# Contracting the spread of the routing weights over 128 rows in place of 64

## The chip, the cores and the metric

The kernel runs on all 8 cores of one Trainium2 chip. Each core computes one of eight batch elements, with no exchange between cores. The metric is the device time in microseconds of the slowest core; the number shown for the kernel before is the median of three runs.

## What is computed

For each batch element there are 256 tokens of 128 features. The program adds to them the result of a cross-attention over 1601 context rows (16 heads of 64), and then the result of a feed-forward layer made of a shared part and a mixture of 16 experts, of which each token takes two. The routing is what the change is about:

```python
logits = jnp.einsum('btc,ec->bte', x, router_w)
top_vals, top_idx = jax.lax.top_k(logits, TOP_K)          # TOP_K = 2
gates = jax.nn.sigmoid(top_vals)
w_full = jnp.zeros((N, E), dtype=x.dtype).at[jnp.arange(N)[:, None], sel].add(gw)
h = jax.nn.silu(gate) * up                                # for every token and expert
out_all = jnp.einsum('neh,ehc->nec', h, down_w)
moe = jnp.einsum('ne,nec->nc', w_full, out_all)
```

Every token goes through all 16 experts, and `w_full` (256 x 16, two entries per row not zero) weighs the results. The kernel applies the weight to the hidden values, ahead of the down projection.

## The kernel before

The program is written engine by engine, each with its own list of instructions and explicit semaphores; nothing reorders it. Most products are made of three matmuls (`split_product`, lines 985 to 989): each fp32 operand is held as a high part and a low part in fp32r, and low x high, high x high and high x low are accumulated.

The attention stage runs over 8 pairs of heads, each over 15 tiles of keys (`scores`, ScalarE's exponentials, a low part by GpSimd on line 468, `values`). It fills the time to about 270 us. In the last pair but one, at its last tile, VectorE prepares the routing: line 876 makes `pattern` from the identity (1 where the partition is e or 32 + e), and line 878 casts it into the 16 matrices of `spreader`, one per expert, each with `W2` = 64 partitions and 128 columns. They lie in the memory of `wk_all`, which is free by then. Behind these casts in VectorE's list come `output` of that pair and the four `latent_shift` steps (lines 756 to 771) of the last pair, for which TensorE waits before the scores of tile 13 of 15.

Then both halves of the tokens are normalised, transposed (line 1197) and multiplied with the router's weights (line 1201). VectorE picks the top two of 16 logits, turns them into gates with GpSimd's help, and writes them into `weight` (128 tokens x 2 halves x `W2` columns, cleared early by GpSimd on line 432), once at column 0 and once at column 32 (line 923). TensorE transposes `weight` (line 1239, through line 982) into `misc` with `W2` output partitions. ScalarE copies this to `weight_t` in fp32r (line 673), which is the high part; VectorE then replaces partitions 32 and up by the low part (line 946). So `weight_t` is `W2` x 256 with the weight of expert e in high part at partition e and in low part at 32 + e, and zeros elsewhere.

The last stage goes over 18 units: 2 of the shared part (unit 0 and 1) and 16 experts. For one unit u:

- `gate_up(u)` on TensorE: six matmuls 128x256 into bank u % 3 of `score`
- silu on ScalarE (line 657), `multiply(u)` on VectorE (line 931)
- `spread(u)` on TensorE for the experts (line 1224): one matmul that contracts `spreader` of the expert with `weight_t`, and so brings the weights of all 256 tokens for this expert to all 128 partitions of `o_ps`, bank u % 2
- `weigh(u)` on VectorE (line 939): product x spread weights; a high part by ScalarE (line 666), a low part by GpSimd (line 491)
- `down(u)` on TensorE: three matmuls that accumulate over all units in one bank of `misc`

TensorE's list interleaves them by hand: in the step of unit u stand `gate_up(u + 5)`, `spread(u + 4)`, `down(u)`. Ahead of the steps the first five `gate_up` are issued, with the transposes of `weight` behind the third and `spread` of units 2 and 3 behind the fourth. VectorE's list in step u is `multiply(u + 5)`, `weigh(u + 4)`, and in steps 0, 2, 4 and 6 also the low part of a late unit's weights, 128x384 (line 833). `spread(u)` waits for `hidden_done` of `weigh(u - 2)`, `gate_up(u)` for `product_done` of `multiply(u - 3)`, `down(u)` for `low_done` of unit u. After the last `down`, ScalarE copies the sum (line 683), TensorE transposes it back, VectorE adds it (line 962) and the result is stored.

Of the kernel before, what the change touches and what calls it, by code (L numbers as in the profile page):

```python
# [18 lines left out]
F32 = mybir.dt.float32  # L19
# [6 lines left out]
P = 128  # L26
CORES, SX, D = 8, 256, 128
# [13 lines left out]
E, HE, SD = 16, 128, 256  # L41
# [20 lines left out]
READY = 2 * BATCH  # L62
IDLE_SPLITS = 4
LATE_STEPS = [2 * i for i in range(UNITS - READY - IDLE_SPLITS)]
W2 = 64
CTX_HALVES = [(LATS, LATS + FULL // 2), (LATS + FULL // 2, KT)]
ACT_ROWS = [range(LATS, LATS + 3), range(KT - 4, KT)]
DVE_ROWS = [range(LATS + 3, LATS + FULL // 2), range(LATS + FULL // 2, KT - 4)]
# [74 lines left out]
def build(nc, a, out):  # L143
    ctx = ExitStack()
    with ctx:
# [3 lines left out]
        def sb(name, shape, dt=F32):  # L149
            return ctx.enter_context(nc.sbuf_tensor(name, shape, dt))  # L150

        def ps(name, shape):
            return ctx.enter_context(nc.psum_tensor(name, shape, F32))
# [43 lines left out]
        wk_all = sb("wk_all", [P, 2, 2, PAIRS, D], F32R)  # L197
# [43 lines left out]
        picked = [sb(f"picked{i}", [P, QT, E]) for i in range(2)]  # L241
        weight = sb("weight", [P, QT, W2])
        weight_t = sb("weight_t", [W2, SX], F32R)
        pattern = sb("pattern", [W2, E])
        warm = sb("warm", [1, 1])
        spreader = wk_all[0:W2].rearrange("p s h t d -> p (s h t) d")[:, 0:E, :]

        buffers = m_all[:].rearrange("p (s t) d -> p s (t d)", t=SX // D)
        gated, product = buffers[:, 0:2], buffers[:, 2:4]
# [7 lines left out]
        misc = ps("misc", [P, MB, 512])  # L257
# [237 lines left out]
        def _(act):  # L495
# [173 lines left out]
            for u in range(LAG):  # L669
                silu(u)  # L670
                if u == 1:
                    act.wait_ge(filled[i], n)
                    nc.scalar.activation(weight_t[:], misc[0:W2, i, 0:SX], ACT.Copy).then_inc(weights_high, 1)
                if u < HIGH_LEAD:
# [11 lines left out]
        def _(dve):  # L686
            link = [0]

            def chain(ins):

                link[0] += 1
                ins.then_inc(dve_order, 1)
                dve.wait_ge(dve_order, link[0])
# [107 lines left out]
            for h, (lo, hi) in enumerate(CTX_HALVES):  # L801
# [5 lines left out]
                if h == 0:  # L807
                    nc.vector.memset(rows_in[:, lo:hi, 0:1], 1.0)
                    i, n = TURNS.taken(("lat",))
# [37 lines left out]
            for p in range(PAIRS):  # L847
                at = slot_uses(p)
                for k in range(KT + 1):
# [23 lines left out]
                    if p == PAIRS - 2 and k == KT - 1:  # L873


                        chain(nc.vector.tensor_tensor(pattern[:], ident[0:W2, 0:E], ident[0:W2, 32:32 + E], ALU.add))
                        for e in range(E):
# [24 lines left out]
            i, n = TURNS.turn(("logits",))  # L902
# [23 lines left out]
            def multiply(u):  # L926
                dve.wait_ge(gated_done, u + 1)
                if u >= SHARED + 2:
                    dve.wait_ge(hidden_done, u - SHARED - 1)
                dst = hidden[:, u % RH, :] if u < SHARED else product[:, u % 2, :]  # L930
                nc.vector.tensor_tensor(dst, gated[:, u % 2, :], score[:, u % SBANKS, SX:W2H], ALU.mult).then_inc(product_done, 1)

            def weigh(u):

                dve.wait_ge(product_done, u + 1)
                dve.wait_ge(spread_done, u - SHARED + 1)
                if u >= RH:
                    dve.wait_ge(low_done, u - RH + 1)
                nc.vector.tensor_tensor(hidden[:, u % RH, :], product[:, u % 2, :], o_ps[:, u % 2, 0:SX], ALU.mult).then_inc(hidden_done, 1)

            for u in range(LAG):
                multiply(u)
                if u == 1:
                    i, n = TURNS.turn(("wt",))
                    dve.wait_ge(weights_high, 1)
                    nc.vector.tensor_tensor(weight_t[32:W2, :], misc[32:W2, i, 0:SX], weight_t[32:W2, :].bitcast(F32),
                                            ALU.subtract).then_inc(emptied[i], 1)
                if SHARED <= u < LAG - 1:
                    weigh(u)
# [9 lines left out]
            i, n = TURNS.turn(("back",))  # L959
# [5 lines left out]
        def _(pe):  # L965
# [68 lines left out]
            def weigh(p, s):  # L1034

                written(("q", p))
                for c, (first, _) in enumerate(KEY_PAIRS):
                    if p == first and s == 0:
                        written(("wk", 1, c))

                def emit(m):
                    for h in range(2):
                        c = slice(SX * h, SX * h + SX)
                        mm(m[:, c], wk[s][h][:, p, :], q_hi[:, c], start=True, stop=False)
                        ins = mm(m[:, c], wk[s][h][:, p, :], q_lo[:, c], start=False, stop=True)
                    return ins
                use(("g", p, s), emit)
# [118 lines left out]
            for _, _, j in FIRST_MAX:  # L1166
                if j < 4:

                    pe.wait_ge(cols_high, min(j + 2, COL_CHUNKS))
                maxima(0, j)  # L1170
                if j % 2 == 1:
                    value_weights(j // 2)
# [118 lines left out]
```

## Time and profile before

| | us |
|---|---|
| median of 3 runs | 321.88 |
| lowest, highest run | 319.27, 322.28 |
| span of the profiled execution, slowest core (core 3) | 313.6 |
| spans of the eight cores | 310.0 to 313.6 |
| TensorE matmul busy | 282.6 (90%) |
| VectorE busy | 219.6 (70%) |
| ScalarE busy | 200.6 (64%) |
| GpSimd busy | 195.3 (62%) |

The profiled execution is listed with its span alone, from the first to the last instruction; the times of runs count in addition what lies around the instructions, and the median is 8.3 us above this span. In the chain of work that ended last, 62% of the span is TensorE's, 23% VectorE's, 6% ScalarE's.

A timeline row gives the start, the duration, the engine, the line and the operation, `out<-in`, then the shape. For a matmul, 64*128 or 128*128 is rows contracted by output partitions, and 128x256 the size of what streams through or comes out. Matmuls overlap in the pipeline, so their durations (0.28 us) exceed the distance from one start to the next; the distance is what a matmul costs in a full stream. "idle before" and the arrow say how long the engine had nothing to do and which instruction released it. PEclk in a window is the clock that TensorE was granted, as a share of 2.4 GHz.

### The profile page before, as it was taken

What the parts mean: (1) busy time and instruction counts of PE and PEld (TensorE: products, weight loads), DVE (VectorE), ACT (ScalarE), POOL (GpSimd) and SP (SyncE); (2) the same over time, 40 slices, a digit from 0 to 9 for tenths busy, and PEclk for the clock granted to TensorE, in tenths of its full rate; (3) what the DMA queues carried; (4) which work ended last, traced back from release to release, by engine and by line L of the source; (5) the groups of instructions that cost most, each with busy time, mean ns of one, the idle gap of its engine ahead of it and who ended that gap; (6) DMA issues with size and microseconds to landing.
All of it is one profiled execution on the core that took longest, in us unless ns stands there. A gap on an engine that the chain in (4) does not pass through costs nothing.

```text
span 313.6 us, 4380 instructions; the slowest of 8 cores (310.0 to 313.6 us)
## 1 busy us (share of the span) xinstructions
PE 282.6 (90%) x1413; PEld 227.0 (72%) x1413; DVE 219.6 (70%) x443; ACT 200.6 (64%) x408; POOL 195.3 (62%) x203
## 2 busy tenths in 40 slices
PE   1289899999999999989999997999999999759995
PEld 1277577778878887768778775887786887558883
DVE  3676447956783687878876975498669997376652
ACT  2685596587568658845784586457755777835442
POOL 3468486456567765655686677367847988364443
PEclk9999999999999999999999999799999999978999
DMA  8600620000000000000000003000000000000000
GB/s 176 215 2 0 247 81 0 0 2 0 2 0 1 2 1 0 2 0 0 0 3 1 0 2 125 0 1 2 0 0 3 0 0 2 1 0 0 3 0 18
DMA packets 2405, 7.01 MB, mean 22 GB/s; under 512 B 525, under 2 KB 1230, under 8 KB 2254
## 3 DMA queue, kind: packets, MB, share of 16 engines
q1 hardware_dynamic: 1950, 6.60, 6.7%
q8 instruction: 11, 0.18, 0.2%
q10 hardware_dynamic: 432, 0.13, 0.2%
q14 instruction: 12, 0.10, 0.1%
HBM read 6.60 MB, written 0.13 MB: 21 GB/s over the span
## 4 chain that ended last, share of the span: by engine, by line
PE 62%; DVE 23%; ACT 6%; DMA 4%; issue 2%; POOL 1%; ACTq 0%; POOLq 0%; DVEq 0%
DVE part_max L743 10%; PE score L987 8%; PE score L989 7%; PE score L988 7%; PE o_ps L987 6%; PE o_ps L989 6%; PE o_ps L988 6%; PE misc L1058 4%; DVE shifted L765 3%; DVE first_split L833 3%; DMA early<-in_wq_t 3%; PE misc L1121 2%; PE misc L1120 2%; PE misc L987 2%; DMA early<-in_units 2%
## 5 line engine op out<-in xcount | busy, mean ns | idle before, releaser
L468 POOL TENSOR_TENSOR p_lo<-p,p_hi 128x512 fp32r<-128x512 f32 (+1 forms) x118 | 155.5, 1324 | 76.9 <-ACT p_hi L545 63.6
L544 ACT ACTIVATE p<-score 128x512 f32<-128x512 f32 (+1 forms) x120 | 72.1, 601 | 73.3 <-PE score L989 72.3
L743 DVE TENSOR_REDUCE part_max<-misc 128x1 f32<-128x464 f32 (+1 forms) x128 | 75.7, 630 | 13.0 <-PE misc L1058 12.2
L545 ACT ACTIVATE p_hi<-score 128x512 fp32r<-128x512 f32 (+1 forms) x120 | 71.6, 596 | 0.0
L987 PE MATMUL o_ps<-p_hi,keys_split 128*128 128x512 f32 (+1 forms) x120 | 48.9, 408 | 0.0
L987 PE MATMUL score<-g_hi,keys_split 128*128 128x512 f32 (+1 forms) x120 | 47.9, 399 | 1.0 <-DVE g_hi L754 1.0
L989 PE MATMUL o_ps<-p_lo,keys_split 128*128 128x512 f32 (+1 forms) x120 | 47.6, 397 | 0.0
L989 PE MATMUL score<-g_lo,keys_split 128*128 128x512 f32 (+1 forms) x120 | 47.6, 397 | 0.0
L988 PE MATMUL o_ps<-p_hi,keys_split 128*128 128x512 f32 (+1 forms) x120 | 47.5, 396 | 0.0
L988 PE MATMUL score<-g_hi,keys_split 128*128 128x512 f32 (+1 forms) x120 | 47.4, 395 | 0.0
L1058 PE MATMUL misc<-keys_split,g_hi 128*128 128x464 f32 x96 | 34.3, 415 | 0.0
L987 PEld LDWEIGHTS score<-g_hi,keys_split 128*128 128x128 f32 (+1 forms) x120 | 22.2, 185 | 6.9 <-issue 1.5
L989 PEld LDWEIGHTS score<-g_lo,keys_split 128*128 128x128 f32 (+1 forms) x120 | 22.3, 186 | 6.1
L989 PEld LDWEIGHTS o_ps<-p_lo,keys_split 128*128 128x128 f32 (+1 forms) x120 | 22.7, 189 | 5.3
L988 PEld LDWEIGHTS score<-g_hi,keys_split 128*128 128x128 f32 (+1 forms) x120 | 22.3, 186 | 5.7
L987 PEld LDWEIGHTS o_ps<-p_hi,keys_split 128*128 128x128 f32 (+1 forms) x120 | 22.7, 190 | 3.0 <-POOL p_lo L468 0.4
L988 PEld LDWEIGHTS o_ps<-p_hi,keys_split 128*128 128x128 f32 (+1 forms) x120 | 22.8, 190 | 2.8 <-issue 0.2
L718 DVE TENSOR_TENSOR q_lo<-misc,q_hi 64x256 fp32r<-64x256 f32 x32 | 13.5, 422 | 14.3 <-ACT q_hi L509 14.0
L1058 PEld LDWEIGHTS misc<-keys_split,g_hi 128*128 128x128 f32 x96 | 18.2, 193 | 6.4 <-issue 1.4
L491 POOL TENSOR_TENSOR p_lo<-p,p_hi 128x256 fp32r<-128x256 f32 x18 | 13.2, 734 | 15.1 <-ACT p_hi L666 15.1
L718 DVE TENSOR_TENSOR g_lo<-misc,g_hi 128x512 fp32r<-128x512 f32 x16 | 10.4, 686 | 13.5 <-ACT g_hi L509 13.5
L657 ACT ACTIVATE m_all<-score 128x256 f32<-128x256 f32 x18 | 6.7, 380 | 13.1 <-PE score L989 13.1
(196 smaller groups left out, 486.3 us busy)
## 6 DMA issues: line engine op xcount, KB each, us to landing
early<-in_units SPq DMA_DIRECT2D x2, 960.0 KB, 5.6
early<-in_units SPq DMA_DIRECT2D x1, 1536.0 KB, 8.1
early<-in_ctx SPq DMA_DIRECT2D x2, 384.0 KB, 5.2
early<-in_wv SPq DMA_DIRECT2D x1, 512.0 KB, 7.0
early<-in_wo_t SPq DMA_DIRECT2D x1, 512.0 KB, 9.5
early<-in_wk_t SPq DMA_DIRECT2D x1, 448.0 KB, 10.2
early<-in_wq_t SPq DMA_DIRECT2D x1, 448.0 KB, 10.5
x_in<-in_x SPq DMA_DIRECT2D x1, 128.0 KB, 2.9
```

Source lines behind the costliest of these rows:

```text
L468: nc.gpsimd.tensor_tensor(p_lo[0:k, n % RP, :], p32[0:k, n % R32, :], p_hi[0:k, n % RP, :].bitcast(F32), ALU.subtract).then_inc(lows_done, 1)
L491: nc.gpsimd.tensor_tensor(hidden_lo[:, u % RH, :], hidden[:, u % RH, :], hidden_hi[:, u % RH, :].bitcast(F32), ALU.subtract).then_inc(low_ ...
L544: nc.scalar.activation(p32[0:k, n % R32, :], score[0:k, n % SBANKS, :], ACT.Exp)
L545: nc.scalar.activation(p_hi[0:k, n % RP, :], score[0:k, n % SBANKS, :], ACT.Exp).then_inc(exps_done, 1)
L718: ins = nc.vector.tensor_tensor(dst, src, hi.bitcast(F32), ALU.subtract)
L743: nc.vector.tensor_reduce(part_max[:, j // 4, j % 4:j % 4 + 1], misc[:, i, 0:width], AX.X, ALU.max).then_inc(emptied[i], 1)
L765: ins = nc.vector.tensor_tensor(shifted[:], row.bitcast(F32), hi.bitcast(F32), ALU.add)
L833: nc.vector.tensor_tensor(w_lo(u), w_raw(u), w_hi(u).bitcast(F32), ALU.subtract).then_inc(units_split, 1)
L987: mm(dst, lo, x_hi, start=start, stop=False)
L988: mm(dst, hi, x_hi, start=False, stop=False)
L989: return mm(dst, hi, x_lo, start=False, stop=stop)
L1058: return mm(m[:, 0:MAXW], lhs(0), cols_hi[:, SX + MAXW * c:SX + MAXW * (c + 1)], start=True, stop=True)
```

## The change

`W2` goes from 64 to 128, and `spreader`, `weight`, `weight_t` and `pattern` grow with it. The added rows are zero in `spreader` and in `weight_t`. Line 946 would cover partitions 32 to 127 and is held to 32 to 63 by the new slice `LOWS`. The order of instructions and their waits stay as they were on all engines; the sizes that differ are those of the two transposes of `weight` (128 output partitions in place of 64), `spread`, the memset of `weight`, ScalarE's copy to `weight_t`, `pattern` and the 16 casts.

```diff
--- before.py
+++ after.py
@@ -62,7 +62,8 @@
 READY = 2 * BATCH
 IDLE_SPLITS = 4
 LATE_STEPS = [2 * i for i in range(UNITS - READY - IDLE_SPLITS)]
-W2 = 64
+W2 = P
+LOWS = slice(32, 64)
 CTX_HALVES = [(LATS, LATS + FULL // 2), (LATS + FULL // 2, KT)]
 ACT_ROWS = [range(LATS, LATS + 3), range(KT - 4, KT)]
 DVE_ROWS = [range(LATS + 3, LATS + FULL // 2), range(LATS + FULL // 2, KT - 4)]
@@ -243,7 +244,7 @@
         weight_t = sb("weight_t", [W2, SX], F32R)
         pattern = sb("pattern", [W2, E])
         warm = sb("warm", [1, 1])
-        spreader = wk_all[0:W2].rearrange("p s h t d -> p (s h t) d")[:, 0:E, :]
+        spreader = wk_all[:].rearrange("p s h t d -> p (s h t) d")[:, 0:E, :]
 
         buffers = m_all[:].rearrange("p (s t) d -> p s (t d)", t=SX // D)
         gated, product = buffers[:, 0:2], buffers[:, 2:4]
@@ -943,7 +944,7 @@
                 if u == 1:
                     i, n = TURNS.turn(("wt",))
                     dve.wait_ge(weights_high, 1)
-                    nc.vector.tensor_tensor(weight_t[32:W2, :], misc[32:W2, i, 0:SX], weight_t[32:W2, :].bitcast(F32),
+                    nc.vector.tensor_tensor(weight_t[LOWS, :], misc[LOWS, i, 0:SX], weight_t[LOWS, :].bitcast(F32),
                                             ALU.subtract).then_inc(emptied[i], 1)
                 if SHARED <= u < LAG - 1:
                     weigh(u)
```

## Rows read from the trace of the kernel before

**Rows 1.** Span and mean granted TensorE clock of two cores.
```profile
core 0: 310.0 us, clock 0.989
...
core 3: 313.6 us, clock 0.981
```

**Rows 2.** Timeline of TensorE, one step (start us, us, engine, line, operation, tiles).
```profile
302.80 0.38 PE L1224 MATMUL o_ps<-weight_t,wk_all 64*128 64x256 f32 x1
303.12 0.39 PE L987 MATMUL misc<-p_hi,keys_split 128*128 128x256 f32 x1
303.34 0.28 PE L988 MATMUL misc<-p_hi,keys_split 128*128 128x256 f32 x1
...
304.17 0.28 PE L989 MATMUL score<-y_lo,keys_split 128*128 128x256 f32 x1
304.38 0.38 PE L1224 MATMUL o_ps<-weight_t,wk_all 64*128 64x256 f32 x1
```

**Rows 3.** Twelve steps: window (busy PE, PEld, DVE, ACT, POOL; clock), then groups in it.
```profile
286.96:305.95 18.99, 18.99 (x121) 15.80 (x121) 12.59 (x31) 8.39 (x24) 8.94 (x13) 1.00 0.00 1
...
L491 POOL TENSOR_TENSOR p_lo<-p,p_hi 128x256 fp32r<-128x256 f32 x13 | 9.6, 735 | 11.2 <-ACT p_hi L666 11.2
L931 DVE TENSOR_TENSOR m_all<-m_all,score 128x256 f32<-128x256 f32 x14 | 5.8, 419 | 6.8 <-ACT m_all L657 6.6
...
L833 DVE TENSOR_TENSOR keys_split<-early,keys_split 128x384 fp32r<-128x384 f32 x4 | 3.3, 814 | 0.0
```

**Rows 4.** First spreads: timeline of TensorE and VectorE, TensorE window (busy, clock, DMA).
```profile
283.37 0.56 PE L987 MATMUL score<-y_hi,first_split 128*128 128x256 f32 x1
283.73 0.41 PE L988 MATMUL score<-y_hi,first_split 128*128 128x256 f32 x1
...
284.58 0.41 PE L989 MATMUL score<-y_lo,first_split 128*128 128x256 f32 x1
284.93 0.50 PE L1224 MATMUL o_ps<-weight_t,wk_all 64*128 64x256 f32 x2
...
285.58 0.28 PE L988 MATMUL score<-y_hi,first_split 128*128 128x256 f32 x1
...
284.16 0.42 DVE L946 TENSOR_TENSOR weight_t<-misc,weight_t 32x256 fp32r<-32x256 f32 x1 [0.71 <-ACT weight_t L673]
...
285.00:285.50 0.50, 0.50 (x3) 1.00 0.00 0
```

**Rows 5.** Timeline behind the last `gate_up`, VectorE and GpSimd.
```profile
306.47 0.42 DVE L931 TENSOR_TENSOR m_all<-m_all,score 128x256 f32<-128x256 f32 x1 [0.82 <-ACT m_all L657]
...
307.75 1.43 POOL L491 TENSOR_TENSOR p_lo<-p,p_hi 128x256 fp32r<-128x256 f32 x2 [0.20 <-ACT p_hi L666]
```

**Rows 6.** Timeline of GpSimd near the memset of `weight`.
```profile
18.05 0.20 POOL L432 MEMSET weight<- 128x128 f32 x1
...
19.78 2.10 POOL L438 TENSOR_TENSOR wq_lo<-early,wq_hi 128x896 fp32r<-128x896 f32 x1 [1.50 <-DVE wq_hi L825]
```

**Rows 7.** VectorE around the `spreader` casts: groups by form, then timeline, TensorE last.
```profile
L878 DVE CAST wk_all<-pattern 64x128 fp32r<-64x128 f32 x16 | 8.8, 620 | 0.0
...
L833 DVE TENSOR_TENSOR first_split<-early,first_split 128x384 fp32r<-128x384 f32 x1 | 1.6, 1560 | 0.0
...
L769 DVE CAST g_hi<-shifted 1x512 fp32r<-1x512 f32 x1 | 1.4, 1404 | 0.0
...
262.65 1.67 DVE L771 TENSOR_TENSOR g_lo<-shifted,g_hi 1x512 fp32r<-1x512 f32 x1
...
265.46 0.40 PE L987 MATMUL score<-g_hi,keys_split 128*128 128x512 f32 x1
```

**Rows 8.** Timeline of VectorE around one L833.
```profile
294.48 0.83 DVE L833 TENSOR_TENSOR keys_split<-early,keys_split 128x384 fp32r<-128x384 f32 x1
295.39 0.42 DVE L931 TENSOR_TENSOR m_all<-m_all,score 128x256 f32<-128x256 f32 x1
295.73 0.41 DVE L939 TENSOR_TENSOR p<-m_all,o_ps 128x256 f32<-128x256 f32 x1
```

## Prediction

> **What bounds the kernel now.** I read the cores first. The slowest spans 313.6 us, the quickest 310.0, and the slow one has the lower mean clock (0.981 against 0.989) [rows 1]. Times count the slowest core, and 3.6 us between cores that run the same program says how far luck with the clock can carry a result.
>
> The change touches the attention stages only in preparations, so the next view is TensorE's timeline in the expert stage. One step there is ten matmuls of 128x256: six of `gate_up` into `score`, one `spread` into `o_ps` (L1224, the only one marked 64*128), three of `down` into `misc`. From the L988 at 303.34 to the L989 at 304.17 there are seven intervals in 0.83 us, 0.1186 us each, and this run crosses from `misc` to `score` and over a semaphore wait of `gate_up` without a longer interval. Around the L1224 it is different: 0.21 us before it, 0.32 to the L987 behind it, 0.22 to 0.23 from that L987 to the L988 [rows 2]. These three intervals sum to 0.75 us where plain ones would be 0.36. So each lone `spread` costs about 0.40 us beyond its own slot.
>
> Twelve such periods fill the window from 286.96 to 305.95: 18.99 us, 1.583 each, TensorE busy throughout at clock 1.00, while GpSimd and VectorE wait there (11.2 us idle before L491, 6.8 before L931) [rows 3]. TensorE is therefore the bound of this stage, and the excess lies on the path.
>
> **The change part by part.** No instruction is added, removed or moved, and no wait is changed. Only sizes are.
>
> *The spread matmul, 64 to 128 rows.* The trace has no 128-row `spread`. The nearest rows are its neighbours: same output of 128x256, same type, 128 rows, 0.1186 us apart [rows 2]. That is the lower end of its price. The upper end is that it keeps the whole 0.52 us (0.1186 + 0.40) it has now. I take the lower end, since the neighbours differ from it in nothing but the operands and the `hidden_done` wait, whose signal comes from a `weigh` more than a step earlier. A step then lasts 10 x 0.1186 = 1.186 us, and 1.583 - 1.186 = 0.397 goes. The last `gate_up` (unit 17) is issued in the step before the L1224 at 305.95, so twelve lone spreads stand ahead of it: 12 x 0.397 = 4.76 us.
>
> The Trainium skill, "TensorEngine Tiling (Array Packing)", section "Tiling Modes", says that a change of tiling mode drains the array. The rows agree in kind: time is lost on both sides of the only 64-row instruction. "TensorE: Matmul & The Clock Gate", section "Single matmul latency", puts a matmul that cannot hide its ends at 166 ns over its columns; two such ends per spread would be an estimate of 12 x 0.33 = 4.0 us, against 4.76 by the rows.
>
> *The pair of spreads and the transposes ahead of it.* TensorE runs at its lower level (1.2 GHz) until about 285: from 283.73 to 284.58 four intervals of 0.21 us. The window from 285.0 shows 1.00 (2.4 GHz) [rows 4]. The two transposes of `weight` produce 64 output partitions now and 128 after. Behind them the L987 to L988 interval is 0.36 us (283.37 to 283.73) where 0.21 is usual: 0.15 goes. That makes TensorE ready for the first spread at 284.58 - 0.15 + 0.21 = 284.64, just behind the VectorE subtraction into `weight_t` that ends at 284.16 + 0.42 = 284.58. Now it starts at 284.93. The two spreads and the first `gate_up` matmul at the old level then put the L987 at 284.64 + 3 x 0.21 = 285.27 less what the clock has risen by then, and the L988 at 285.25 to 285.4, against 285.58 now [rows 4]. I take 0.3 us (bounds 0.15 and 0.4).
>
> *After the last `gate_up`.* From there the end is set by single tiles passed along: `multiply` 17 at 306.47, `weigh` 16 behind it, its copy on ScalarE, the low parts of units 16 and 17 on GpSimd from 307.75 (1.43 us for two), the last `down` [rows 5]. None of them waits for a spread (`weigh` 17 does, but GpSimd is still on unit 16). The saving on spreads 16 and 17 is worth nothing, and this tail moves forward whole.
>
> *What stays hidden.* GpSimd's memset of `weight` doubles, 0.20 to at most 0.4 us; GpSimd then idles 1.50 us before `wq_lo` [rows 6]. That idle time covers it; uncovered it would cost 0.2. ScalarE's copy to `weight_t` and VectorE's 16 casts into `spreader` cover twice the partitions with the same elements in each. For these the rows [rows 7] say that partitions are free: a cast of one partition x 512 takes 1.40 us and a subtraction of 128 x 384 1.56, both slowed by GpSimd working beside them. If it were not so, see the third rival.
>
> *What is late next.* With 1.186 us a step VectorE must do two `multiply`, two `weigh` and, in the first steps, one L833 in 2.37 us. From the rows: 0.91 from an L833 to the next `multiply`, 0.34 on to the `weigh`, and as much again from a `weigh` to what follows: 0.91 + 4 x 0.34 = 2.3 us [rows 8]. It just fits. GpSimd needs 0.735 a step. A late VectorE is felt at `spread(u+6)`, which waits for `weigh(u+4)`: by these durations there is some 0.6 us in hand behind an L833.
>
> Sum: 4.76 + 0.3 + 0 = 5.06 us off the profiled execution, 313.6 to 308.5. Its own total time is not listed; the median of the three runs, 321.88, lies 8.3 above its span, and I take this distance as fixed: 316.8 us.
>
> **Rivals.**
>
> 1. *VectorE becomes the bound in the first eight steps.* L833 takes 0.81 us in the mean there [rows 3], but the same subtraction takes 1.56 us in the attention stage, where GpSimd works beside it [rows 7]. Denser steps raise GpSimd's share from 0.735/1.583 to 0.735/1.186, 46% to 62%. At 1.56, VectorE needs 2.3 + 0.7 = 3.0 us for two steps, 0.65 more than TensorE; four times is 2.6, less the 0.6 in hand, 2.0 lost. Saving 3.1, time 318.8. Against it: the overlap grows only by a third, and 1.0 us for L833 would still fit within the margin.
>
> 2. *The excess belongs to the waits or to the bank, not to the 64 rows.* `spread` and `down` each wait for a semaphore and change banks. Then padding changes nothing but the 0.15 at the transposes: 321.7. Against it: `gate_up` waits and changes banks too without an excess, and the widened transposes show one without an L1224 near. In the same direction points the Trainium skill, "TensorEngine Tiling (Array Packing)", section "Overview": a contraction of 64 rows or fewer underuses the full array, and row tiling is the remedy. But no row here shows two 64-row tiles at work together, so there is nothing that padding gives up.
>
> 3. *Slower: the spreader casts grow with their partitions.* Place: VectorE from 249.12, 16 casts, 8.8 us busy [rows 7]. Behind them in VectorE's queue stand the last pair's `latent_shift` steps, which end at 262.65 + 1.67 = 264.32, and TensorE needs them for the scores at 265.46 [rows 7]: 1.14 us in hand. If a cast takes twice as long, 8.8 - 1.1 = 7.7 us are lost and 5.06 gained: 324.5. It decides against the change once the casts grow by over 6.2 us (0.39 each). Against it: the one-partition row above, as long as the 128-partition ones.
>
> **How the numbers follow.** Forecast 0.78, rival one 0.12, rival two 0.06, rival three 0.04. The predicted time is 316.8. A comparison of this kernel tells about 1% (3.2 us) from no change, so the line for faster is 318.66. The forecast lies below it, rival one half of the time: 0.78 + 0.06 = 0.84 faster; the other half of rival one and rival two give 0.12 for no change; rival three 0.04 for slower. The range: below, the fastest run before was 319.27, and less 5.06 that is 314.2, as if every core ran like core 0. Above it takes in rival one, 319.1. It leaves out rivals two and three and a little at each edge.
>
> **What would show it.** Right: the spreads marked 128*128, 0.12 us from their neighbours on both sides; steps of 1.19 us; about 14.2 us for the twelve periods that take 18.99 now; the interval behind the transposes of `weight` back at 0.21; the time from the last `gate_up` to the end unchanged. Rival one: TensorE gaps in the steps with an L833, released by VectorE, and L833 over 1.2 us. Rival two: 128-row spreads with the old intervals. Rival three: L878 over 1 us in the mean and TensorE idle near 265. The prediction is wrong if the step stays above 1.3 us, or if it shrinks and the span does not.

## The result, and the profile after

| | before | after |
|---|---|---|
| median, us | 320.98 (4 runs, 319.27 to 322.28) | 316.76 (4 runs, 316.32 to 318.05) |
| ratio after/before, 95% interval | | 0.9869 [0.9831, 0.9907] |
| span of the profiled execution, slowest core | 313.6 (core 3) | 316.3 (core 4) |

The kernel is faster by 1.3%, by 4.2 us in the medians (3.0 to 5.4 by the interval). The prediction said 316.8. But the spans in the table's last row go the other way: the profiled execution of after is 2.7 us *longer* than that of before. Whoever compares the two pages alone reads a loss. So the first view is again the one of the cores.

Span and mean granted clock of the cores, after:

```profile
core 0: 306.6 us, clock 0.987
...
core 4: 316.3 us, clock 0.982
...
core 7: 307.7 us, clock 0.983
```

Five cores (core 0, 2, 3, 5 and 7) span 306.6 to 309.7 us, some 4 us below the 310.0 to 313.6 of before [rows 1]; cores 1, 4 and 6 are late, with 311.9 to 316.3. The mean clock doesn't give them away (core 7: 0.983 and 307.7; core 4: 0.982 and 316.3). So the change is read on landmarks inside each core, and the late cores are a question of their own, taken up in the experiments. The landmarks are the second transpose of `y`, the first pair of spreads, the first lone spread, the thirteenth, and the end. Medians over the eight cores of one profiled execution, in us:

| | before | after | difference |
|---|---|---|---|
| second transpose of `y` to the first pair of spreads | 7.27 | 7.25 | -0.02 |
| the pair to the first lone spread | 2.02 | 1.73 | -0.29 |
| first lone spread to the 13th (12 periods) | 18.94 | 14.38 | -4.56 |
| the 13th to the end | 7.59 | 7.69 | +0.10 |
| second transpose of `y` to the end | 35.80 | 31.03 | -4.78 |

The next view is the timeline of TensorE in one step of after, on core 4, to be laid beside [rows 2]:

```profile
302.55 0.29 PE L990 MATMUL score<-y_lo,keys_split 128*128 128x256 f32 x1
302.68 0.28 PE L1225 MATMUL o_ps<-weight_t,wk_all 128*128 128x256 f32 x1
302.79 0.28 PE L988 MATMUL misc<-p_hi,first_split 128*128 128x256 f32 x1
302.91 0.28 PE L989 MATMUL misc<-p_hi,first_split 128*128 128x256 f32 x1
...
303.86 0.28 PE L1225 MATMUL o_ps<-weight_t,wk_all 128*128 128x256 f32 x1
```

The spread is marked 128*128 and cannot be told from its neighbours: 0.13 us before it, 0.11 to the next, 0.12 on. From one L1225 to the next are 302.68 to 303.86, 1.18 us where it was 1.58.

The twelve periods as a window (busy time of PE, PEld, DVE, ACT, POOL; granted clock; DMA), and the groups in it, for [rows 3]:

```profile
294.22:308.59 14.37, 14.37 (x122) 14.25 (x121) 12.72 (x31) 9.18 (x25) 9.08 (x13) 1.00 0.01 2
```

```profile
L492 POOL TENSOR_TENSOR p_lo<-p,p_hi 128x256 fp32r<-128x256 f32 x13 | 9.8, 756 | 6.2 <-ACT p_hi L667 6.2
L932 DVE TENSOR_TENSOR m_all<-m_all,score 128x256 f32<-128x256 f32 x14 | 5.7, 416 | 2.4 <-ACT m_all L658 2.0
...
L834 DVE TENSOR_TENSOR keys_split<-early,keys_split 128x384 fp32r<-128x384 f32 x4 | 3.5, 875 | 0.0
```

TensorE is still busy throughout at clock 1.00. VectorE does the same 31 instructions, but its idle time before `multiply` has gone from 6.8 to 2.4 us and it is now busy for 12.72 of 14.37. The L834 that rival one feared takes 0.875 us in place of 0.814, not 1.56.

The head of the stage, for [rows 4], and the one place where the steps are not clean:

```profile
290.97 0.59 PE L983 MATMUL misc<-ident,weight 128*128 128x128 f32 x2
291.25 0.43 PE L988 MATMUL score<-y_hi,first_split 128*128 128x256 f32 x1
291.52 0.28 PE L989 MATMUL score<-y_hi,first_split 128*128 128x256 f32 x1
...
292.49 0.50 PE L1225 MATMUL o_ps<-weight_t,wk_all 128*128 128x256 f32 x2 [0.23 <-DVE weight_t L947]
...
294.57 0.28 PE L990 MATMUL misc<-p_lo,first_split 128*128 128x256 f32 x1
294.80 0.36 PE L988 MATMUL score<-y_hi,first_split 128*128 128x256 f32 x1
294.99 0.28 PE L989 MATMUL score<-y_hi,first_split 128*128 128x256 f32 x1
```

The interval behind the transposes is 0.27 us here where it was 0.36 on core 3 of before, but the wider transposes did not shorten it. The granted clock rises within it: it is 0.50 in the window 290.00 to 291.25 and 1.00 from 291.52 on. Core 2 of after, whose clock is still 0.50 there (window 283.29 to 284.50), has the same 128-partition transposes and keeps the 0.36:

```profile
283.01 0.63 PE L983 MATMUL misc<-ident,weight 128*128 128x128 f32 x2
283.29 0.56 PE L988 MATMUL score<-y_hi,first_split 128*128 128x256 f32 x1
283.65 0.41 PE L989 MATMUL score<-y_hi,first_split 128*128 128x256 f32 x1
...
284.50 0.41 PE L990 MATMUL score<-y_lo,first_split 128*128 128x256 f32 x1
284.72 0.56 PE L1225 MATMUL o_ps<-weight_t,wk_all 128*128 128x256 f32 x2
```

What did shrink on such a core is the interval ahead of the pair: 0.22 us (284.50 to 284.72) where core 3 of before has 0.35 (284.58 to 284.93 [rows 4]). The wait of 0.23 us for the low part of the weights (L947) is not new either: it stands on the cores whose clock rises some 6 us behind the second transpose of `y`, on core 0 of before as well (0.22 us, released by L946).

In the first period two intervals are long, 0.23 and 0.19 in place of 0.12, together 0.18 us; the other eleven have none. The `gate_up` of unit 6 at 294.80 waits there for `multiply` of unit 3, which VectorE ends at 294.23 + 0.42 = 294.65:

```profile
294.23 0.42 DVE L932 TENSOR_TENSOR m_all<-m_all,score 128x256 f32<-128x256 f32 x1 [0.76 <-ACT m_all L658]
```

The end, for [rows 5]:

```profile
309.21 0.42 DVE L932 TENSOR_TENSOR m_all<-m_all,score 128x256 f32<-128x256 f32 x1 [0.42 <-ACT m_all L658]
...
310.49 1.42 POOL L492 TENSOR_TENSOR p_lo<-p,p_hi 128x256 fp32r<-128x256 f32 x2 [0.19 <-ACT p_hi L667]
```

From the last `multiply` to GpSimd's last pair are 1.28 us as before, and that pair takes 1.42 (1.43). The tail moved forward nearly whole; from the 13th spread to the end it is 7.69 us against 7.59.

The casts, for [rows 7], over 128 partitions now:

```profile
L879 DVE CAST wk_all<-pattern 128x128 fp32r<-128x128 f32 x16 | 8.8, 624 | 0.0
```

624 ns for 620: twice the partitions are free for VectorE.

### The profile page after: what moved, and what is told of

It is laid out like the page before. It is cut to its first block, busy times and chain, and to the rows that moved or that the text cites. A ratio compares the mean times of both kernels' runs of the same rounds, so it can differ in the third digit from the quotient of the medians.

```text
span 316.3 us, 4380 instructions; the slowest of 8 cores (306.6 to 316.3 us)
## 1 busy us (share of the span) xinstructions
PE 283.6 (90%) x1413; PEld 230.1 (73%) x1413; DVE 220.3 (70%) x443; ACT 201.2 (64%) x408; POOL 195.9 (62%) x203
## 4 chain that ended last, share of the span: by engine, by line
PE 62%; DVE 23%; ACT 6%; DMA 4%; issue 2%; POOL 1%; ACTq 0%; POOLq 0%; DVEq 0%
DVE part_max L744 10%; PE score L988 7%; PE score L990 7%; PE score L989 7%; PE o_ps L988 6%; PE o_ps L990 6%; PE o_ps L989 6%; PE misc L1059 5%; DVE shifted L766 3%; DMA early<-in_wq_t 3%; DVE first_split L834 3%; PE misc L1122 2%; PE misc L1121 2%; PE o_ps L1010 2%; DVE first_split L839 2%
## 5 line engine op out<-in xcount | busy, mean ns | idle before, releaser
L1059 PE MATMUL misc<-keys_split,g_hi 128*128 128x464 f32 x96 | 36.4, 438 | 0.0
L989 PEld LDWEIGHTS score<-g_hi,keys_split 128*128 128x128 f32 (+1 forms) x120 | 22.3, 186 | 5.7
L1059 PEld LDWEIGHTS misc<-keys_split,g_hi 128*128 128x128 f32 x96 | 19.0, 202 | 7.3 <-issue 3.0
L719 DVE TENSOR_TENSOR q_lo<-misc,q_hi 64x256 fp32r<-64x256 f32 x32 | 13.5, 422 | 14.3 <-ACT q_hi L510 14.0
L719 DVE TENSOR_TENSOR g_lo<-misc,g_hi 128x512 fp32r<-128x512 f32 x16 | 10.4, 686 | 13.5 <-ACT g_hi L510 13.5
L834 DVE TENSOR_TENSOR first_split<-early,first_split 128x384 fp32r<-128x384 f32 x10 | 14.7, 1468 | 0.3
## 6 DMA issues: line engine op xcount, KB each, us to landing
early<-in_wk_t SPq DMA_DIRECT2D x1, 448.0 KB, 11.2
```

Of the source, the lines that this page charges most:

```text
L719: ins = nc.vector.tensor_tensor(dst, src, hi.bitcast(F32), ALU.subtract)
L834: nc.vector.tensor_tensor(w_lo(u), w_raw(u), w_hi(u).bitcast(F32), ALU.subtract).then_inc(units_split, 1)
L989: mm(dst, hi, x_hi, start=False, stop=False)
L1059: return mm(m[:, 0:MAXW], lhs(0), cols_hi[:, SX + MAXW * c:SX + MAXW * (c + 1)], start=True, stop=True)
```

## The experiments

Unless it is said otherwise, the numbers are medians over the eight cores, between the landmarks above. The 12 periods and the tail repeat within some 0.1 us from one execution to the next, where the times of whole runs do not. The section ahead of the first pair hangs on where the clock rises: on single cores of the same kernel it is 6.4 to 7.3 us. e4, e5, e7 and e8 were executed once each. Every ratio below is to the kernel before, in runs of the same job.

### Which part of the change carries the gain

*e1*: the spread contracts 128 rows, the transposes of `weight` stay at 64.

```diff
-        weight_t = sb("weight_t", [W2, SX], F32R)
-        pattern = sb("pattern", [W2, E])
+        weight_t = sb("weight_t", [P, SX], F32R)
+        pattern = sb("pattern", [P, E])
...
-        spreader = wk_all[0:W2].rearrange(...)
+        spreader = wk_all[:].rearrange(...)
...
+            nc.gpsimd.memset(weight_t[:].bitcast(F32), 0.0)
...
-                    nc.scalar.activation(weight_t[:], misc[0:W2, i, 0:SX], ACT.Copy).then_inc(weights_high, 1)
+                    nc.scalar.activation(weight_t[0:W2, :], misc[0:W2, i, 0:SX], ACT.Copy).then_inc(weights_high, 1)
...
```

> Only the contraction of the 16 spreads is widened to 128 rows; weight and its two transposes keep 64 columns and 64 output partitions. Mode theory (time is lost whenever a 64-row matmul stands between 128-row ones): the twelve periods from the first lone spread on take 14.4 us as after the change (18.99 before), and from the second transpose of y to the end 31.1 us, at most 0.2 more (36.1 before). Rival (a good part of the gain comes from the widened transposes and what they feed): the second figure stays above 32.

Measured: 12 periods 14.33 us, the pair to the first lone spread 1.72, to the end 30.98; median of the runs 315.6, ratio 0.991 [0.9872, 0.9947]. TensorE on core 1:

```profile
282.25 0.63 PE L983 MATMUL misc<-ident,weight 128*64 128x128 f32 x2
282.53 0.56 PE L988 MATMUL score<-y_hi,first_split 128*128 128x256 f32 x1
282.89 0.36 PE L989 MATMUL score<-y_hi,first_split 128*128 128x256 f32 x1
```

The interval behind the 64-partition transposes is 0.36 us, as it is behind the 128-partition ones on core 2 of after. *e2* is the reverse: `weight` and its transposes at 128, the spread still contracts 64.

```diff
-        weight = sb("weight", [P, QT, W2])
-        weight_t = sb("weight_t", [W2, SX], F32R)
+        weight = sb("weight", [P, QT, P])
+        weight_t = sb("weight_t", [P, SX], F32R)
...
-                mm(o_ps[...], spreader[:, u - SHARED, :], weight_t[:], ...)
+                mm(o_ps[...], spreader[:, u - SHARED, :], weight_t[0:W2, :], ...)
...
-            use(("wt",), lambda m: turned(lambda t: weight[:, t, :], QT)(m[0:W2]))
+            use(("wt",), lambda m: turned(lambda t: weight[:, t, :], QT)(m))
```

> Only weight and its transposes are widened to 128 output partitions; the spreads contract 64 rows. Mode theory: twelve periods 19.0 us, and the interval behind the transposes falls from 0.36 to 0.21 us, so the time from the second transpose of y to the end is 35.9 to 36.1 us. Rival (the transposes carry part of the gain): under 35.5 us.

Measured: 12 periods 18.94, to the end 35.77 against 35.80 of before; ratio 1.0052 [1.0, 1.0103]. The expected fall of the interval behind the transposes to 0.21 did not come: on core 3, at the lower clock, it is 0.36 (283.25 to 283.61), and ahead of the spreads stand 0.35 us as before. So the rows of the spread carry all of the gain, the -0.29 of the pair's section too. By the landmarks e1 is the same kernel as after.

### Which row count is enough, and what is being paid

*e3* pads to 96 rows.

```diff
-W2 = P
+W2 = 96
```

> The changed kernel with W2 = 96. Mode theory with a mode chosen by size (64 rows fit in half the array, 96 need all of it): the spreads show as 128 rows and the twelve periods take 14.4 us, as with 128. Rival (anything that differs from the neighbours' 128 rows loses time): 19.0 us.

Measured: 12 periods 14.32, to the end 30.93, ratio 0.9939 [0.9881, 0.9998]. The tile's view on core 1 has the instruction as `96*128 96x256`:

```profile
L1225 PE MATMUL o_ps<-weight_t,wk_all x2: 281/284/286, 298.4 to 299.6; 96*128 96x256 f32 x2
```

96 rows stream like 128; of the three counts tried (64, 96 and 128) only 64 pays. *e4* asks whether it is a price per matmul or per change between shapes. The kernel before, with each lone spread issued twice in a row:

```diff
+                mm(o_ps[:, u % 2, 0:SX], spreader[:, u - SHARED, :], weight_t[:], start=True, stop=True)
                 mm(o_ps[:, u % 2, 0:SX], spreader[:, u - SHARED, :], weight_t[:], start=True, stop=True).then_inc(...)
```

> The kernel before, each spread issued twice in a row into the same bank (the same result). Mode theory: the second one of a pair is in the mode already and costs a plain 0.12 us, so the twelve periods take 19.0 + 12 x 0.12 = 20.4 us. Rival (each 64-row matmul costs 0.52 us by itself): 19.0 + 12 x 0.52 = 25.2 us.

Measured: 12 periods 20.29, that is (20.29 - 18.94)/12 = 0.113 us for each second spread. The rows of core 1:

```profile
287.05 0.28 PE L989 MATMUL score<-y_lo,first_split 128*128 128x256 f32 x1
287.26 0.39 PE L1224 MATMUL o_ps<-weight_t,wk_all 64*128 64x256 f32 x1
287.49 0.28 PE L1225 MATMUL o_ps<-weight_t,wk_all 64*128 64x256 f32 x1
287.69 0.38 PE L987 MATMUL misc<-p_hi,first_split 128*128 128x256 f32 x1
287.92 0.28 PE L988 MATMUL misc<-p_hi,first_split 128*128 128x256 f32 x1
```

Between the first and the last row are 0.21 + 0.23 + 0.20 + 0.23 = 0.87 us for four intervals; with one spread it is 0.75 to 0.76 for three [rows 2]. The excess of 0.40 us is paid once for going from 128 rows to 64 and back; another 64-row matmul inside costs only its columns. The Trainium skill, "TensorEngine Tiling (Array Packing)", section "Tiling Modes", has this as a drain of the array when the tiling mode changes. By that rule the trace agrees, in that 0.40 us go with the change there and back and not with the second matmul; that it is a drain, no row shows. *e5* is the control, the same doubling on the kernel after:

> The changed kernel, each spread issued twice. A 128-row spread costs 0.12 us: twelve periods 14.4 + 12 x 0.12 = 15.8 us. If VectorE were the real bound of the changed kernel in these steps, the added work would partly hide: under 15.0 us.

Measured: 15.45, 1.07 more than 14.38. All eight cores read 15.45; if the 0.18 us of the first period are gone here, which the equal figures suggest, each extra one costs (1.07 + 0.18)/12 = 0.104 us, close to the 0.113 of e4. 64 rows or 128, the second spread costs about its columns. It does not hide behind VectorE, so VectorE was not the bound of after by itself.

*e6* tries to keep 64 rows and pay half as often, with two spreads issued together at every second step:

```diff
-                if u + LAG - 1 < UNITS:
-                    spread(u + LAG - 1)
+                if u % 2 == 0:
+                    for v in (u + LAG - 1, u + LAG):
+                        if v < UNITS:
+                            spread(v)
```

> The kernel before, 64 rows, with the spreads of two units issued side by side in every second step, so that six groups stand ahead of the last gate_up in place of twelve. Mode theory: 6 x 0.40 = 2.4 us less from the second transpose of y to the end, 33.7 us. Rival (each 64-row matmul costs 0.52 us by itself, from its waits or its start): 36.1 us as before.

Measured: to the end 34.66, 1.15 less than before and not the 2.4 less expected; median 318.18, ratio 0.9975 [0.9887, 1.0064], no change clear of noise. The rows of core 3 show why (TensorE, then VectorE):

```profile
290.43 0.28 PE L989 MATMUL score<-y_lo,first_split 128*128 128x256 f32 x1
290.63 0.67 PE L1224 MATMUL o_ps<-weight_t,wk_all 64*128 64x256 f32 x2
291.23 0.39 PE L987 MATMUL misc<-p_hi,first_split 128*128 128x256 f32 x1
291.46 0.28 PE L988 MATMUL misc<-p_hi,first_split 128*128 128x256 f32 x1
```

```profile
290.45 0.41 DVE L939 TENSOR_TENSOR p<-m_all,o_ps 128x256 f32<-128x256 f32 x1
```

The pair takes 0.20 + 0.60 + 0.23 = 1.03 us for what would be 4 x 0.1186 = 0.47, an excess of 0.56 per pair. The second spread of a pair needs the bank that this `weigh` reads until 290.86, so part of the 0.16 over 0.40 is that wait. The halving of the switches fits e4, but the experiment mixes it with a new wait, and as a measure of the switch it is inconclusive.

### How much cover there was

*e7* is rival three made real: before, with the 16 casts done twice.

```diff
                         for e in range(E):
                             ins = nc.vector.tensor_copy(spreader[:, e, :], pattern[:, e:e + 1].to_broadcast([W2, P]))
+                        chain(ins)
+                        for e in range(E):
+                            ins = nc.vector.tensor_copy(spreader[:, e, :], pattern[:, e:e + 1].to_broadcast([W2, P]))
```

> The kernel before with the 16 spreader casts issued twice. The prediction's third rival reckoned 1.14 us in hand behind the casts: 8.8 - 1.1 = 7.7 us later at the scores of the last tile but one, so the second transpose of y comes near 285 us on a core that has it at 277.5. Rival (VectorE has more in hand there): under 3 us later.

Measured, the group of the added casts (L881; the first 16 read 8.8 us, 620 ns, as in [rows 7]) and two timeline rows of core 4:

```profile
L881 DVE CAST wk_all<-pattern 64x128 fp32r<-64x128 f32 x16 | 3.4, 283 | 0.0
```

```profile
264.39 0.68 DVE L771 TENSOR_TENSOR g_lo<-shifted,g_hi 1x512 fp32r<-1x512 f32 x1
...
265.21 0.47 PE L990 MATMUL score<-g_hi,keys_split 128*128 128x512 f32 x1 [2.59 <-DVE g_lo L771]
```

The place is as the rival had it: TensorE idles 2.6 us before these scores on all eight cores, released by L771. The size was not: the second pass took 3.4 us, not 8.8. From the first cast to the end of L771 it was 15.20 us before and is 18.96 now, 3.76 more; to the scores it was 16.34 and is 19.10, 2.76 more. The difference, 1.0 us, is what there was in hand, against the 1.14 read from the trace. Why one and the same cast takes 620 ns in one pass and 283 in the next was not settled: GpSimd was busy for 88% of the first pass and for 69% of the second.

*e8* asks how far after is from rival one: the low part of the late weights (L834) is computed twice in each of the four steps, on the kernel after.

```diff
+                    v = READY + late
+                    chain(nc.vector.tensor_tensor(w_lo(v), w_raw(v), w_hi(v).bitcast(F32), ALU.subtract))
-                    unit_low(READY + late)
+                    unit_low(v)
```

> The changed kernel with the four low parts of late units (128x384 on VectorE) issued twice, 0.9 us more each. If VectorE just fits into the steps, as reckoned, with some 0.6 us in hand, the twelve periods grow from 14.4 by 4 x 0.9 - 0.6 = 3.0 us less what the gaps give back, to 16.5 to 17.4. Rival (VectorE has ample time there): 14.4 to 14.8.

Measured: 12 periods 17.99, 3.6 more, for 3.9 us more on VectorE: on core 0 the four added ones take 0.874 each, and the four that were there 0.977 in place of 0.875. One of TensorE's spreads on core 1 (their group has 2.6 us of idle time, all released by L940):

```profile
292.66 0.39 PE L1227 MATMUL o_ps<-weight_t,wk_all 128*128 128x256 f32 x1 [0.74 <-DVE p L940]
```

TensorE waits for `weigh` at the spread, where the prediction put it. But only 0.3 us of 3.9 was absorbed, in the whole eight steps. The margin is not 0.6 us behind each L834: it is used up by the first one, since nothing restores it. VectorE's pace is read from one L834 to the next of these rows of core 1, with the added instruction between (now L960, 0.91 and 0.03 behind it):

```profile
287.61 0.98 DVE L834 TENSOR_TENSOR keys_split<-early,keys_split 128x384 fp32r<-128x384 f32 x1
...
290.02 0.91 DVE L960 TENSOR_TENSOR keys_split<-early,keys_split 128x384 fp32r<-128x384 f32 x1
290.96 0.98 DVE L834 TENSOR_TENSOR keys_split<-early,keys_split 128x384 fp32r<-128x384 f32 x1
```

3.35 us for two steps, less the 0.94 of the addition, are 2.41; with L834 at the 0.875 of after it would be 2.31 (an estimate from these rows), against TensorE's 2.37. In the kernel after, VectorE and TensorE are nearly level in these eight steps.

### What makes a core late

After, run again beside the two kernels below:

> The changed kernel once more, beside the two that follow. From the second transpose of y to the end 31.05 us on most cores, 4.8 less than before; the spans of single cores fall into a group near 307 and one near 314, and the time is the longest span plus 1.8 us, so 315 to 317.

Measured: to the end 31.06; median 316.22 of 4 runs, three of them 316.1 to 316.6 and one 310.5. In that one no core was late (306.7 to 308.7). In every run of every kernel whose spans are listed, the time is the longest span plus 1.7 to 1.9 us (318.05 with 316.3; 316.53 with 314.7). So a late core decides the result, by 6 us.

Core 4 and core 0 of the profiled execution of after differ early. A 64x128 matmul of the first keys (groups between 20 and 50 us, core 4 first, then core 0):

```profile
L1007 PE MATMUL o_ps<-early 64*128 64x128 f32 x16 | 4.1, 437 | 0.0
```

```profile
L1007 PE MATMUL o_ps<-early 64*128 64x128 f32 x16 | 2.6, 307 | 0.0
```

On the late cores 1, 4 and 6 its group reads 437 ns, on the others 285 to 307. The intervals between 256-column matmuls tell the same. TensorE's timeline on core 4, and a window there (columns as above):

```profile
19.18 0.58 PE L1045 MATMUL misc<-q_hi,wk_all 128*128 128x256 f32 x1 [1.31 <-DVE q_lo L719]
...
19.77 0.41 PE L1045 MATMUL misc<-q_hi,wk_all 128*128 128x256 f32 x1
19.98 0.41 PE L1046 MATMUL misc<-q_lo,wk_all 128*128 128x256 f32 x1
```

```profile
20.00:24.00 4.00, 4.00 (x17) 3.47 (x17) 2.76 (x6) 3.20 (x8) 2.42 (x2) 1.00 0.02 4
```

0.21 us per matmul is the pace of the lower level in [rows 4], although the clock column reads 1.00. The column reads 1.00 there because the trace holds no record of the clock yet: its first one, a rise to 1.00, comes at 38.8 us on core 4, 36.9 on core 1 and 36.7 on core 6, and at 20.9 to 22.3 us on the five others. The pace changes with it: on core 4 a 256-column matmul takes 0.22 us at 37.73 and 0.12 at 40.83. From the first L1045 to the first scores of the attention are 24.6 to 24.7 us on the late cores and 17.7 to 18.3 on the others. So the late rise is worth 6.2 to 7 us; the rest of core 4's lateness stands ahead of it, where its `t2k` is at TensorE at 13.12 us and core 0's at 11.34.

Why the clock of one core rises at 22 us and that of another at 39 is not shown. Ahead of it TensorE works with gaps on all of them: core 4 has 5.42, 6.58, 1.38 and 1.31 us, core 0 6.18, 4.05, 1.38 and 1.31, and cores 1 and 6, also late, have only 3.2 us where core 4 has 6.58.

*e9* fills these gaps with transposes of the identity into a bank that nobody reads until it is overwritten (40 of them: 16, 14, 5 and 5 at four waits in the first 20 us). They change no result.

```diff
+            def warm_up(n):
+                for _ in range(n):
+                    nc.tensor.transpose(score[:, SBANKS - 1, 0:P], ident[:], ident[:])
             pe.wait_ge(consts_done, 1)
+            warm_up(16)
...
+            warm_up(14)
             pe.wait_ge(t2k_done, 1)
             keys(1, 0)
```

> The changed kernel with 40 transposes of the identity into an unused bank, placed where TensorE waits in the first 18 us (16, 14, 5, 5). Clock theory (the cores that end 6 to 8 us late are those on which TensorE stays at its lower level up to about 38 us, because it idled before): L1007 takes 0.27 us on all cores, no core ends above 310 by this cause, and the slowest core is 4 to 7 us quicker than in the changed kernel, 309 to 313. Rival (the late cores come from something else, such as when the loads arrive): the group of late cores stays and the time is 315 to 317, or more by what the transposes delay.

Measured: median 309.75 us, with runs of 308.28, 309.42, 310.08 and one of 334.91 in which cores 0 and 1 had a clock of 0.80; the ratio, 0.9652 [0.9583, 0.972], is without that one. In the profiled execution the spans are 304.2 to 306.5, no core is late, L1007 takes 279 to 285 ns on all eight, and the first rise of the clock is recorded at 5.0 to 10.8 us. The `t2k` matmul starts at 10.5 to 12.5 us, where it is 11.2 to 13.5 in after and 10.4 to 12.3 in before, so when the loads arrive explains about 1 us at most. *e10* adds 20 and 8 such transposes at the two waits for the normalised halves near 270 us:

```diff
             for t in range(QT):
+                warm_up((20, 8)[t])
                 pe.wait_ge(normed, t + 1)
```

> The kernel above with 28 more such transposes where TensorE waits for the normalised tokens ahead of the router (20 and 8). Clock theory: TensorE stays at 2.4 GHz into the first gate_up matmuls, and the time from the second transpose of y to the first spread falls from 7.27 to about 6.35 us, as on the few cores that were at the higher level there by themselves; 0.9 us less than the kernel above. Rival (that stretch hangs on VectorE and GpSimd): 7.1 to 7.3 us and no gain, or a loss if the transposes delay the tokens.

Measured: 308.23 (307.76 to 308.85), ratio 0.9599 [0.9548, 0.9651]. The time from the second transpose of `y` to the first spread falls from 7.28 to 6.03 us, and to the end from 31.15 to 30.13. Core 0:

```profile
269.20 2.35 PE L1147 MATMUL score<-ident 128*128 128x128 f32 x20
272.07 0.33 PE L1207 MATMUL misc<-ident,y 128*128 128x128 f32 x1 [0.53 <-DVE y L892]
...
275.15 0.28 PE L989 MATMUL score<-y_hi,first_split 128*128 128x256 f32 x1
275.27 0.28 PE L990 MATMUL score<-y_lo,first_split 128*128 128x256 f32 x1
...
279.57 0.50 PE L1234 MATMUL o_ps<-weight_t,wk_all 128*128 128x256 f32 x2 [0.59 <-DVE weight_t L947]
```

The first `gate_up` matmuls are 0.115 us apart, at 2.4 GHz, where they were 0.21 at 1.2 [rows 4]. Only 1.25 us come of it, since TensorE then waits for `weight` and `weight_t` (0.59 us here), and 0.2 of them are lost again in the twelve periods, which take 14.52. This is the fastest version of the study.

*e11* puts the same 68 transposes on the kernel before, to see whether the two gains add.

> The kernel before, 64 rows, with the same 68 transposes as the version with both places filled. It takes the late cores out of the comparison. If the change is worth 4.8 us whatever the clock does at the start, this kernel takes 308.2 + 4.8 = 313.0 us, and the second transpose of y to the end 30.1 + 4.8 = 34.9 us. Rival (part of the measured gain came from which cores happened to be late): under 311.5 us. The twelve periods take 18.94 us in either case.

Measured: 318.49, not the 313.0 expected, with the kernel before at 321.79 beside it; but cores 4 to 7 had a clock of 0.94 to 0.97 in all six runs, so the total says little, and whether the two gains add up in it stays open. On cores 0 to 3 the median span is 309.5 against e10's 304.3, and from the second transpose of `y` to the end it is 34.57 against 30.13, with 12 periods of 18.94. L1006 is at its short duration on all cores. So padding is worth 4.4 us between the landmarks, after a filled start, as it was worth 4.8 without.

## Why the prediction came out, and where it was wrong

**The bound and the mechanism: right.** TensorE bound this stage, and 0.40 us per lone 64-row spread was on the path. e1 and e2 assign all of the gain to the rows of the spread. e4 shows what the prediction had left open: the price belongs to the change of shape, once each way, and not to the matmul.

**4.76 us for twelve periods: 4.56.** On core 3's window, 18.99 less 4.76 is 14.23; after has 14.37. The missing 0.14 is the stall of the first period, for `multiply` of unit 3. The Trainium skill's figure ("TensorE: Matmul & The Clock Gate", "Single matmul latency") had given an estimate of 4.0; the rows were nearer.

**0.3 us at the head, of it 0.15 from the transposes: near in total, wrong in its parts.** The step that failed is the 0.36 us of the interval behind them "where 0.21 is usual: 0.15 goes". It is 0.36 behind 128-partition transposes too (core 2 of after, core 3 of e2), so nothing goes there, and e1 without them is as fast. What goes instead on a core like core 3, with the lower clock until the pair, is 0.13 ahead of the pair and 0.28 behind it: both belong to the spreads' own change of shape, which this part of the sum left out. The medians over the cores shrink by 0.31.

**Nothing from the tail, nothing from memset, copy and casts: right, within 0.1 us.** The tail lost 0.1. The casts take 624 ns for 620. The sum was 5.06 and the landmarks give 4.78. Cores with the clock at the same place come nearer: core 3 of before has 36.04 to the end and core 2 of after 31.05, 4.99 less.

**"8.3 above its span, and I take this distance as fixed": wrong.** It is 1.7 to 1.9 us, in every run. The profiled execution of before had no late core (its first clock records are at 20.0 to 22.1 us on all eight) and would count some 315.4, an estimate from 313.6 + 1.8; the 321.88 of the median run means a slowest core of some 320.1. The predicted 316.8 is 321.88 less 5.06, and that it fell on the measured 316.76 is in part luck: the four runs of before have a median of 320.98, 0.9 lower, and the median saving was 4.2, 0.9 smaller. Such a subtraction also needed the median run of after to have a late core, as it had. In the same way the low end, "as if every core ran like core 0", was built on the wrong thing: the one run of after that was without a late core took 310.5, far below 314.2.

**Rival one (VectorE becomes the bound): refuted as priced, and close in fact.** L834 stayed at 0.875 us and no step with it shows a gap. But "some 0.6 us in hand behind an L833" was too much: e8 found 0.3 for all four together. Each of the four slower by 0.1 us would already cost time (an estimate from these numbers).

**Rival two (waits or banks): refuted.** The waits and banks are as they were and the intervals are gone; in e4 the second spread, with 64 rows in the same bank, costs 0.113 us.

**Rival three (casts): refuted for the change**, and its place confirmed by e7: 1.0 us in hand for 1.14 read. Its price of 7.7 us assumed that 16 more casts cost what the first 16 cost; they took 3.4 us and put L771 off by 3.76.

## What to carry to other kernels

A matmul of 64 rows alone in a stream of 128-row ones costs 0.40 us more than its columns; pad it with zeros (96 rows are enough), or put such matmuls side by side, where one behind the first cost 0.113 us in e4, no more than its columns (e6, which tried it with two units, ran into a wait for the bank). Read a per-core gain between landmarks on every core before looking at the slowest core's span, and look for the reason of a late core at the start of the program: here filling TensorE's waits in the first 20 us was worth more than the change itself (some 7 us from after to e9). When a stage's bound is shortened, work out what the runner-up has left over the whole stage and not at one step, since a margin is spent once.

## What the runs showed of the hardware that was not expected

- 96 rows behave like 128 (0.12 us per 256 columns), a lone 64-row matmul does not.
- The change of shape costs about 0.09 us on the way in and 0.31 on the way out, counted in the intervals of [rows 2], and another 64-row matmul between costs 0.113.
- The first rise of TensorE's clock comes at 20.9 to 22.3 us on some cores of one execution and at 36.7 to 38.8 on others, and decides which is the slowest: 437 or 285 to 307 ns for the same matmul at 20 to 35 us, and spans of 311.9 to 316.3 or 306.6 to 309.7. The mean granted clock (0.982 and 0.983) and the page's clock line do not show it; the intervals do.
- The distance between the time of a run and its longest span was 1.7 to 1.9 us throughout.
- The same VectorE cast took 620 ns in one pass of 16 and 283 in the next one (e7), for a reason that stayed open.
